# Last layers of a DLRM tower in eight equal chunks, one step a turn, with VectorE copying in the last turn

### Which function is being tuned?

```python
# e: 1024 samples x 39 fields x 32, gathered from 39 tables
def _cin_layer(h0, h, W):
    Wr = W.reshape(F0, Fi, K)
    return jnp.einsum('bid,bjd,ijk->bkd', h0, h, Wr)
conv1 = _cin_layer(x, x, W1)                       # x = e, W1 (1521, 128)
hidden1, final1 = conv1[:, :64, :], conv1[:, 64:, :]
conv2 = _cin_layer(x, hidden1, W2)                 # W2 (39 * 64, 128)
z = jnp.sum(jnp.concatenate([final1, conv2], axis=1), axis=2)
h = jnp.concatenate([z, dense_ctx], axis=1)        # 208 wide
h = jnp.maximum(h @ W_top1 + b_top1, 0.0)          # 512
h = jnp.maximum(h @ W_top2 + b_top2, 0.0)          # 256
y = h @ W_top3
```

### Which lines change?

All chunks are of four groups. A chunk's conv2, final1 and three MLP layers stand in five turns that follow each other, and the third layer of a chunk falls into the turn of the next one's conv2. The last chunk's other steps stand in the drain, as before, but the second MLP layer of the chunk before it now stands in turn 32, ahead of the last `gram`. In turn 32 VectorE takes both copies of the hidden layer and the three `gq` copies of each fill; ScalarE keeps the two `pq` copies.

```diff
-PAIRS = [(0, 4), (4, 8), (8, 16), (16, 24), (24, 28), (28, 32)]
-TOPS = PAIRS
-CONV2_AT = [[(5, 0, 20)], [(9, 0, 20)], [(17, 0, 10), (18, 10, 20)], [(25, 0, 10), (26, 10, 20)], [(29, 0, 20)], [(33, 0, 20)]]
-CONV2_ENDS = [at[-1][0] for at in CONV2_AT]
-FINAL1_AT = [6, 10, 19, 27, 30, 33]
-MLP1_AT = [6, 10, 19, 27, 30, 33]
-MLP2_AT = [7, 11, 20, 28, 33, 33]
+CHUNK = 4
+CONV2_AT = [4 * c + 5 for c in range(8)]
+FINAL1_AT = [4 * c + 6 for c in range(7)] + [33]
+MLP1_AT = [4 * c + 7 for c in range(7)] + [33]
+MLP2_AT = [4 * c + 8 for c in range(7)] + [33]
+MLP3_AT = [4 * c + 9 for c in range(7)] + [33]
...
 # VectorE, behind its last product
+            k = NK - 1
+            dve.wait_ge(s_main, NP * NK)
+            dve.wait_ge(s_ht, k)
+            nc.vector.tensor_copy(h_sb[:, :], bank_H[k % 2][:, :]).then_inc(s_h, 1)
+            dve.wait_ge(s_ht, NK)
+            dve.wait_ge(s_pg, NF * (k - 1))
+            nc.vector.tensor_copy(hx[:, k % 2, :, 0:HID].rearrange("p (g t) c -> p t g c", g=2),
+                                  bank_T[:, :].rearrange("p (t g c) -> p t g c", t=TH, g=2)).then_inc(s_hT, 1)
+            for j, (t0, t1) in enumerate(FILLS):
+                dve.wait_ge(s_pg, NF * k + j + 1)
...
+                for p0, n, i0 in GPACK:
+                    last = nc.vector.tensor_copy(gq[p0:p0 + n, :, cols], src[HID:HID + n, i0:i0 + THIRD])
+                last.then_inc(s_gqc, 1)
...
 # ScalarE
                     copy(pq[0:HID, :, cols], src[0:HID, 0:ILO])
-                    copy(pq[HID:P, 0:IHI, cols], src[0:HID, ILO:F])
-                    for p0, n, i0 in GPACK:
-                        last = copy(gq[p0:p0 + n, :, cols], src[HID:HID + n, i0:i0 + THIRD])
+                    last = copy(pq[HID:P, 0:IHI, cols], src[0:HID, ILO:F])
+                    if k < NK - 1:
+                        for p0, n, i0 in GPACK:
+                            last = copy(gq[p0:p0 + n, :, cols], src[HID:HID + n, i0:i0 + THIRD])
                     last.then_inc(s_pgc, 1)
...
             for k in range(NK + 1):
-                if k > 0:
+                if 0 < k < NK:
                     copy_hidden(k - 1)
                     copy_hiddenT(k - 1)
...
 # TensorE, before the third fill of the last gram, and before the last final1
+                if k == NK - 1 and j >= 2:
+                    pe.wait_ge(s_gqc, j - 1)
...
+                if c == NCH - 1:
+                    pe.wait_ge(s_gqc, NF)
...
             def mlp1(c):
...
                 for m in range(MC1):
                     cols = slice(m * P, (m + 1) * P)
-                    bank = bank_C[(mlp_count(c) + m) % 2]
-                    copied(mlp_count(c) + max(0, m - 1))
...
+                    if m == 0:
+                        copied(c, 2)
+                    bank = copied(c, 1 + m)
+                    matmul(bank[:, 0:CW], wt1c_sb[:, cols], c2_sb[:, :], True, False)
+                    matmul(bank[:, 0:CW], wt1f_sb[:, cols], f1_sb[:, col:col + CW], False, True).then_inc(s_fin, 1)
```

### What does the profiler show before the change?

The page is one execution under the profiler, slowest core; times in us unless marked ns, Lnnn a source line. Parts: engine busy times, 40 slices in busy tenths (PEclk is TensorE's granted clock), DMA queues, the critical chain, the costliest instruction groups (busy, mean ns, idle before and its releaser), DMA issues.

```text
span 488.6 us, 7324 instructions
## 1 busy us (share of the span) xinstructions
PE 417.2 (85%) x2432; PEld 224.8 (46%) x2432; DVE 290.3 (59%) x454; ACT 288.4 (59%) x925; POOL 312.6 (64%) x324
## 2 busy tenths in 40 slices
PE   0006689799999999997788999999999999999977
PEld 0001244346554655542333665554435556575466
DVE  3415776767665776657776776666766676567000
ACT  1002257666777666774667566668866654666752
POOL 4777777777777777777777777777777777000000
PEclk9999688989999999998899999999999999999989
DMA  8575777888787778788888887888888988880000
GB/s 236 112 215 158 225 206 239 225 243 242 215 238 219 260 194 267 204 244 235 202 239 252 247 231 230 221 246 226 230 238 225 258 231 217 221 238 27 1 1 0
DMA packets 43932, 99.66 MB, mean 204 GB/s; under 512 B 9803, under 2 KB 21973, under 8 KB 43766
## 3 DMA queue, kind: packets, MB, share of 16 engines
q1 hardware_dynamic: 32002, 90.37, 61.9%
q0 software_dynamic: 10240, 5.26, 8.0%
q10 hardware_dynamic: 1652, 3.56, 2.7%
HBM read 90.76 MB, written 8.39 MB: 203 GB/s over the span
## 4 chain that ended last, share of the span: by engine, by line
POOL 54%; PE 21%; issue 17%; DMA 4%; ACT 3%; SPq 1%; DVE 0%
POOL gath L172 54%; PE bank_C L351 8%; PE bank_H L351 8%; PE bank_G L351 3%; DMA xh<-xs_d 2%; DMA gath<-in_table,ids_sb 1%; ACT gq L247 1%; PE bank_T L358 1%; DMA base_sb<-in_base 1%; ACT pq L247 1%; ACT xblk L247 0%; PE bank_X L366 0%; ACT top L247 0%; SPq L194 0%; ACT hx L247 0%
## 5 line engine op out<-in xcount | busy, mean ns | idle before, releaser
L172 POOL DMA_INDIRECT gath<-in_table,ids_sb x320 | 312.4, 976 | 102.4 <-issue 97.2
L224 DVE TENSOR_TENSOR z<-op 117x512 f32<-117x512 f32 x448 | 280.1, 696 | 151.3 <-DMA op<-xs_d 115.1
L351 PE MATMUL bank_H<-z,w1s 117*64 117x512 f32 x896 | 226.4, 630 | 45.1 <-DVE z L224 44.9
L351 PEld LDWEIGHTS bank_H<-z,w1s 117*64 117x64 f32 x896 | 56.9, 140 | 143.8 <-issue 103.3
L351 PEld LDWEIGHTS bank_G<-xblk,hx 128*103 128x103 f32 x512 | 70.2, 174 | 55.2 <-issue 39.1
L351 PE MATMUL bank_G<-xblk,hx 128*103 128x156 f32 x512 | 86.6, 314 | 1.0 <-ACT hx L247 0.7
L247 ACT ACTIVATE gq<-bank_G 39x156 f32<-39x156 f32 (+5 forms) x288 | 80.3, 279 | 3.3
L247 ACT ACTIVATE xblk<-bank_X 32x156 f32<-32x156 f32 x256 | 74.3, 290 | 2.2
L247 ACT ACTIVATE pq<-bank_G 64x240 f32<-64x240 f32 (+1 forms) x192 | 64.5, 336 | 14.8 <-PE bank_G L351 10.9
L247 ACT ACTIVATE hx<-bank_T 128x512 f32<-128x512 f32 x32 | 19.3, 603 | 80.0 <-PE bank_T L358 77.7
L247 ACT ACTIVATE hx<-bank_X 128x156 f32<-128x156 f32 x64 | 19.2, 300 | 45.0 <-PE bank_X L366 44.5
(11 more groups left out here) (19 smaller groups left out, 74.5 us busy)
## 6 DMA issues: line engine op xcount, KB each, us to landing
op<-xs_d SPq DMA_DIRECT2D x160, 468.0 KB
gath<-in_table,ids_sb POOLq DMA_INDIRECT x320
xh<-xs_d SPq DMA_DIRECT2D x32, 156.0 KB
xs_d<-gath SPq DMA_DIRECT2D x32, 140.0 KB
xs_d<-gath SPq DMA_DIRECT2D x32, 100.0 KB
w2f<-in_w ACTq DMA_DIRECT2D x1, 1280.0 KB, 9.4
wt_sb<-in_wt ACTq DMA_DIRECT2D x1, 512.0 KB
xs_d<-gath SPq DMA_DIRECT2D x32, 15.0 KB
```

Source lines behind the costliest of these rows:

```text
L172: pool.indirect_dma_start(out=gath[:, k % NG, j, :], out_offset=None, in_=table, in_offset=bass.IndirectOffsetOnAxis(ap=ids_sb[:, k, j:j + ...
L224: nc.vector.tensor_tensor(z[:, n, cols], op[:, k % NO, a, cols], op[:, k % NO, b, cols], ALU.mult).then_inc(s_z, 1)
L351: return nc.tensor.matmul(dst, lhsT, rhs, start=first, stop=last)
```

### What were the times without the change?

| | us |
|---|---|
| median of three runs (489.88 to 495.86) | 490.37 |
| the profiled execution's own time | 490.46 |
| its span | 488.6 |
| busy: TensorE / VectorE / ScalarE / GpSimd | 417.2 / 290.3 / 288.4 / 312.6 |
| TensorE at 128 columns, from the chain of waits: final1 | 1.69 |
| first MLP layer (two halves of 1.16) | 2.33 |
| second MLP layer / third | 2.07 / 0.39 |
| conv2 on 256 columns, half of its fields | 4.32 |
| the last transposes of x end (turn 31) | 456.85 |

### Faster or slower?

Run time went down by 3.0%.

| | us |
|---|---|
| median with the change (475.32 to 479.64, 4 runs) | 476.02 |
| median before, beside it (489.88 to 495.86, 4 runs) | 490.56 |
| ratio | 0.9699, 95% interval 0.9634 to 0.9764 |
| the profiled execution, before and after | 490.46 and 479.64 |
| its span, before and after | 488.6 and 477.8 |

The kernel is 3.0% faster: 14.5 us, where 9.4 were forecast.

What follows compares the result with a forecast made beforehand. GpSimd's gathers were taken to bound the kernel up to turn 25, TensorE's chain of waits after. Gains of 10.5 us at x(31) and 1.9 in the drain, 12.4 at best, less 3, gave 9.4: 481.0 us, range 476 to 487.

Steps and rivals of the forecast that it cites:

- The lag at turn 30: TensorE transposes xh(30) at 442.46 though it can be there at about 433.1; the 9.3 us come from the chunk of eight.
- Four turns need 50.1 us of TensorE against 52 of gathers: With chunks of four, four turns of TensorE (50.1 us) fit under four groups of gathers (some 52), so the lag should vanish.
- x(31) comes 10.5 us earlier: Turns 29 and 30 take 14.65 and 11.5 us from 420.1, so x(31)'s transposes come at about 446.3, not 456.9.
- The drain saves 1.9 us: Last hidden copy to conv2 takes 7.6 us instead of 9.5, with copies on VectorE; the 14 us after it stay.
- Three microseconds off for lag left and for waits on ScalarE: Taken off the 12.4 us at best, for lag left by the conv2 turns and waits on ScalarE in the two banks.
- The way to a slower kernel: Each step waits for ScalarE's other copies, 1 us lost a turn: 15 us over seven chunks, about 493 us; slower 0.03.

### Why the prediction had the mechanism and undersized the gain

The main cause of the 14.5 us is the end of the chunks of eight: with the lists alone changed to eight chunks of four, the kernel took 481.38 us against 490.61, 9.2 of them. In the profile of that run, of its fastest execution, TensorE reached the last group's x 10.7 us earlier; from the x of turn 25 to that of turn 31 it took 80.0 us instead of 88.5. The second is VectorE in the last turn: alone it took 5.5 us off (485.11 us), and on top of the chunks of four 4.2 (477.21). Below, x(k) is the transposes of x in turn k, and its distance is the time from the end of the last gather of group k+1, which the load of x stands behind.

**The lag at turn 30 (9.3 us over what the gathers allow) comes from the chunk whose last layers fall into turns 25 to 28.** Right for the kernel before. TensorE waited 1.22 us for the load of x(25), at a distance of 16.7 us, so nothing was late there; at x(30) the distance was 27.1. With the lists alone changed it was 16.6 and 18.4. The lag was 10.4 us, not 9.3: the forecast counted its 17.6 us from the start of a gather instruction (350.57, which ends at 351.51), but for turn 30 from 0.3 us behind the end of one.

What the forecast did not see is why a chunk of eight is dear: while it fills, turns without last layers leave TensorE waiting for x and planes. Between 180 and 300 us it stood for 10.3 us before, and for 2.3 and 4.7 in two profiles of the new kernel. In the kernel before, the work that came late for it was made up in the empty turns 21 to 24 (the distance fell from 25.9 us at x(21) to 16.7 at x(25)). Where no empty turns follow, it is not made up: with one chunk of eight kept, for groups 8 to 16, and all later ones of four, the kernel was 7.1 us slower than with fours alone (488.44 against 481.38), though turns 21 and up hold the same work. A late chunk of eight alone was not run.

**Four turns need 50.1 us of TensorE against 52 of gathers, so the lag should vanish.** Both figures were off, towards each other. Four turns take 50.85 us, mostly since the first MLP layer waits 1.14 us for ScalarE in its turn: the next turn starts 12.98 us later, where 9.80 and 2.33 make 12.13. Four groups of gathers take 51.15 (the last gather of group 19 ended at 261.76 us, that of group 31 at 415.21; 51.0 in the new kernel). The slack is 0.2 to 0.3 us, not 1.9, so the lag shrank but did not vanish: at x(30) the distance was 27.1 us before, 22.5 and 21.2 in two profiles of the new kernel, 18.4 with the lists alone changed.

**x(31) comes 10.5 us earlier.** Near the mark: 456.63 to 445.80, 10.8 us, in the second profile of the new kernel; 8.4 in the first, which had a load of 13.27 us in its chain. Part of this is luck. The sum dated the load for turn 29 1.0 us too late, and it set a start against the end of the old transposes (start to start it gives 10.3). In the second profile TensorE was still 2.1 us behind at turn 29 (a distance of 18.8), but the last gather of group 30 had ended 1.7 us earlier than before (400.76 against 402.47); one profile of each kernel does not show whether the change did that.

**The drain saves 1.9 us.** Right in kind: 2.4 us (31.97 to 29.60 from x(31) to the end). The forecast counted only the queue behind ScalarE (and two of five copies of a fill on VectorE, where it takes three). The trace before holds a second cost: TensorE waited 2.24 us for a hidden copy and 0.69 for the next, its granted clock read 0.66 between 465 and 470 us (partly at 1.2 instead of 2.4 GHz), and the last gram's first two fills took 3.28 us, 1.75 in the new kernel at 1.00. The Trainium skill's page "TensorE: Matmul & The Clock Gate", section "HAM oscillation — how this bites in real kernels", tells of a kernel in which waits for data between bursts of matmuls bring the lower clock back, so that each burst starts slow. The trace shows the same behind waits for ScalarE's copies of 2.24 and 0.69 us, shorter than that kernel's. Against this gain stands the first MLP layer of the chunk before the last, which the new order puts into turn 31: with VectorE's copies in the old order it is 27.85 us from x(31) to the end, 1.75 less than in the new kernel.

**Three microseconds off for lag left and for waits on ScalarE.** This is the step that failed, with the date of the load that it was taken from. For turn 29 the forecast had 7.9 us less these 3, so 4.9; against the end of the gathers TensorE gained 6.8 there (a distance of 25.6 before, 18.8 in the second profile). The lag left was 2.1 us, and the late date of the load already held 1.0 of it, so that 1.1 was to be taken off and not 3. The waits on ScalarE are there, 0.7 us in four turns (50.85 against 50.1), but four turns stay just below the gathers, so they did not pile up: the distance was 19.3 us at x(9) and 18.8 at x(29). Turns 29 and 30 hold no first MLP layer and took 26.3 us, as forecast (26.15). In all, the second profile shows 13.2 us (490.46 to 477.28): 6.8 at turn 29, 1.7 by gathers that ended earlier, 2.3 in turns 29 and 30, 2.4 in the drain. The two comparisons of medians show 14.5 and 13.9; what makes the rest is open.

**The way to a slower kernel: 1 us lost in each turn.** It did not come: 0.7 us in four turns is less than a fifth of that. By the slack it was near, since 0.2 to 0.3 us is all that four turns have; a kernel whose turns of TensorE take longer than the gathers was not run.

**What the two parts do to each other.** The new order without VectorE's copies took 482.87 us. It reached the last group 12.2 us earlier and gave 4.1 back in the drain: the first MLP layer of the chunk before the last now stands there, ScalarE's copies left TensorE standing, and the granted clock fell twice, so that the last conv2 took 6.33 us instead of 4.70. One step a turn was not shown to matter: with chunks of four in three turns (final1 and the first MLP layer in one, the other two layers in the next) and VectorE's copies, 477.21 us, the ratio to before is 0.9723, that of the full change beside it 0.9724.

### What carries over to other kernels?

When two engines run at nearly the same rate (here 50.85 us of TensorE against 51.15 of gathers for four groups), work that waits for a large batch is not free: the idle turns while the batch fills are made up only if emptier turns follow (6.9 us were not, with one chunk of eight ahead of chunks of four), so cut batches to the size at which each turn has something to do. Take the slack from turn starts over several periods, and date a transfer from the same event wherever it is compared; then take lag off a forecast once, not twice. In a drain, price an idle stretch of TensorE as a wait and look for a lower granted clock behind it.

### What did the runs show that was not expected?

- The granted clock fell behind short waits. In the kernel before, waits of 2.24 and 0.69 us came ahead of the 3.28 us gram; in the new order with ScalarE's copies, waits of 1.13 and 0.95 us came ahead of the first fall and one of 0.94 and one of 1.87 us ahead of the second, with TensorE 3.10 and then 2.19 us busy of 5. In the new kernel a wait of 1.14 us in the same place, with TensorE 3.86 us busy of 5, had no fall behind it.
- ScalarE and VectorE read one bank at the same time, ScalarE at nearly its usual speed. The timeline of the new kernel's last turn:

```profile
461.10 1.52 ACT L252 ACTIVATE pq<-bank_G 64x240 f32<-64x240 f32 x4 [0.43 <-PE bank_G L356]
461.10 2.86 DVE L232 COPY gq<-bank_G 39x156 f32<-39x156 f32 x9 [1.89 <-PE bank_G L356]
```

Both start at 461.10. ScalarE needs 0.38 us a copy against 0.36 before. VectorE needs 0.32, ScalarE took 0.30 for the same copies; no run has them on VectorE alone. ScalarE reads partitions 0 to 63 and VectorE 64 to 102. The Trainium skill's page "PSUM — Partial Sum Buffer", section "PSUM bank collisions raise a hardware error", says that two engines may use a bank at once if their partitions lie in different quarters; the trace agrees, with these two rows.

- The hidden copy of 128 by 512 out of PSUM takes 0.69 us on VectorE and 0.60 on ScalarE: the slower engine was the better choice here, because it was free.
